# Both ends of the last norm stage reordered, six projections' bias rows made later

## The edit

The bias products and foldings numbered 2, 3 and 4 (`bsum`, and slots 0 of l1's group and 1 to 5) move from norm steps 3 and 4 to behind the second projection of z2; the bias addition on GpSimd is cut in two, its second part and the splitting of `bsum` moved behind the mean subtraction, and the three copies to `BB` moved from behind the first gate of z2 to behind the last. At the front of the last norm stage the activation table is loaded before the first `z_copy` instead of behind the last, and the last two channels of the last einsum result go to bank 3 and are copied by VectorE. At its end the minimum of piece 7 is made on ScalarE (as a Relu of the negative), pieces 6 and 7 are added to x on VectorE in four parts by channels, and each pair of transposes waits for its quarter.

```diff
--- before.py
+++ after.py
@@ -111,10 +111,10 @@
         PIECES = 2
         NZ = 16
         pair_bank = [2, 6, 4, 0]
-        cen_bank = [0, 1, 5, 0, 1, 5, 6, 7, 4, 1, 5, 6, 7, 4, 1, 5]
+        cen_bank = [0, 1, 5, 7, 4, 0, 6, 7, 4, 1, 5, 6, 7, 4, 1, 5]
         proj_bank = [6, 7, 4, 5]
 
-        BIASES = [(6, 8, 6, 0), (8, 10, 6, 256), (0, 1, 7, 0), (5, 6, 7, 128), (1, 5, 4, 0)]
+        BIASES = [(6, 8, 6, 0), (8, 10, 6, 256), (0, 1, 2, 0), (5, 6, 2, 128), (1, 5, 3, 0)]
         NORM = [1, 2, 3, 0, 0]
 
 
@@ -224,10 +224,16 @@
                 eng.wait_ge(s["t5c"], n + 1 - by_dve)
 
         def elu_exp(act, n):
+            if n == 7:
+
+                act.wait_ge(s["u5"], 8)
+                act.activation(um[:, n % 2, :], sig5[:, 16 * n:16 * n + 16, :].rearrange("p j c -> p (j c)"), ACT.Relu,
+                               scale=-1.0).then_inc(s["um5"], 1)
             act.wait_ge(s["um5"], n + 1)
             if n >= 2:
                 act.wait_ge(s["y5"], n - 1)
-            act.activation(ue[:, n % 2, :], um[:, n % 2, :], ACT.Exp).then_inc(s["ue5"], 1)
+            act.activation(ue[:, n % 2, :], um[:, n % 2, :], ACT.Exp, scale=-1.0 if n == 7 else 1.0)\
+                .then_inc(s["ue5"], 1)
 
         def elu_add(dve, n):
             U = sig5[:, 16 * n:16 * n + 16, :].rearrange("p j c -> p (j c)")
@@ -368,7 +374,7 @@
                 .then_inc(s["w_in"], 16)
             sp.wait_ge(s["side_set"], 3)
             sp.wait_ge(s["p_set"], 1)
-            sp.wait_ge(s["x2"], 8)
+            sp.wait_ge(s["x2"], 10)
             sp.dma_start(xrows.ap()[0:C * P, :].rearrange("(i c) w -> i (c w)", c=C),
                          XR[:].rearrange("p c w -> p (c w)")).then_inc(s["xr_out"], 16)
 
@@ -436,6 +442,17 @@
                 pool.tensor_scalar(brow[:, ZS - 1:NA, q, :], bb_[:, ZS - 1:NA, :], ident[:, q:q + 1], None,
                                    ALU.mult).then_inc(s["brow_set"], 1)
 
+            pool.wait_ge(s["rs_set"], 3)
+            pool.wait_ge(s["brow_set"], 2 * Q)
+            pool.tensor_tensor(RS[:, ZS:SLOTS], RS[:, ZS:SLOTS], brow[:, ZS - 1:NA], ALU.add).then_inc(s["rs_set"], 1)
+
+            for k in range(NCH):
+                d = slice(k * CH, (k + 1) * CH)
+                pool.wait_ge(s["amu"], 1)
+                pool.tensor_tensor(ZA[:, :, d], ZA[:, :, d], mu[:, d].unsqueeze(1).to_broadcast([P, C, CH]),
+                                   ALU.subtract).then_inc(s["acen"], 1)
+            pool.wait_ge(s["rs_set"], 6)
+            pool.tensor_tensor(RS[:, 1:ZS], RS[:, 1:ZS], brow[:, 0:ZS - 1], ALU.add).then_inc(s["rs_set"], 1)
             pool.wait_ge(s["bsum_set"], 1)
             pool.tensor_copy(bhi[:], bsum).then_inc(s["b_step"], 1)
             pool.wait_ge(s["b_step"], 1)
@@ -444,16 +461,6 @@
             pool.tensor_copy(bmid[:], bsum).then_inc(s["b_step"], 1)
             pool.wait_ge(s["b_step"], 3)
             pool.tensor_tensor(bsum, bsum, bmid[:], ALU.subtract).then_inc(s["b_step"], 1)
-
-            pool.wait_ge(s["rs_set"], 5)
-            pool.wait_ge(s["brow_set"], 2 * Q)
-            pool.tensor_tensor(RS[:, 1:SLOTS], RS[:, 1:SLOTS], brow, ALU.add).then_inc(s["rs_set"], 1)
-
-            for k in range(NCH):
-                d = slice(k * CH, (k + 1) * CH)
-                pool.wait_ge(s["amu"], 1)
-                pool.tensor_tensor(ZA[:, :, d], ZA[:, :, d], mu[:, d].unsqueeze(1).to_broadcast([P, C, CH]),
-                                   ALU.subtract).then_inc(s["acen"], 1)
             pool.wait_ge(s["acen"], NCH)
             pool.wait_ge(s["ars"], 2)
             pool.wait_ge(s["bb_set"], 3)
@@ -461,7 +468,7 @@
                 d = slice(k * CH, (k + 1) * CH)
                 pool.tensor_tensor(ZD[:, d, :], ZA[:, :, d].rearrange("p c j -> p j c"),
                                    rsd[:, d].unsqueeze(2).to_broadcast([P, CH, C]), ALU.mult).then_inc(s["anorm"], 1)
-            for n in range(7):
+            for n in range(6):
                 x_add(pool, n)
             pool.wait_ge(s["ein"], 8)
             pool.iota(count_r, pattern=[[1, P], [0, C]], base=0, channel_multiplier=0, **imp)\
@@ -535,13 +542,11 @@
 
             def centre(g):
                 pe.wait_ge(s[("z2a_in", "z2b_in", "z3a_in", "z3b_in")[g // 4]], 16)
-                if g == 7:
-                    pe.wait_ge(s["bsum_set"], 1)
-                if g in (6, 7, 8):
-
-                    pe.wait_ge(s["rs_set"], g - 3)
-                elif g > 2:
-                    pe.wait_ge(s["zn"], g - 2 if g < 6 else g - 4)
+                if g == 6:
+                    pe.wait_ge(s["rs_set"], 3)
+                used = [h for h in range(g) if cen_bank[h] == cen_bank[g]]
+                if used:
+                    pe.wait_ge(s["zn"], used[-1] + 1)
                 pe.matmul(bank[cen_bank[g]][:, :], cenz[:], Z23[:, g // 8, 4 * (g % 8):4 * (g % 8) + 4, :]
                           .rearrange("p i j -> p (i j)"), start=True, stop=True).then_inc(s["cenz"], 1)
 
@@ -581,8 +586,8 @@
                     .then_inc(s["varz"], 1)
                 if g < NZ - 2:
                     centre(g + 2)
-                if g in (2, 3, 4):
-                    bias_products(2 * g - 4, min(2 * g - 2, 5))
+                if g == 2:
+                    bias_products(0, 2)
                 if g >= NZ - 2:
                     channel_sum(4 * (g - NZ + 2), 4 * (g - NZ + 3))
 
@@ -596,7 +601,7 @@
                     pe.wait_ge(s["zn"], (12, 13, 14, 16)[m])
                 if m == 0:
                     pe.wait_ge(s["one_in"], 16 + before)
-                pe.wait_ge(s["rs_set"], 6)
+                pe.wait_ge(s["rs_set"], 4)
                 o = bank[proj_bank[m % 4]]
                 for h in range(2):
                     mm = pe.matmul(o[:, 256 * h:256 * h + 256], z[:, 2 * m + h, :],
@@ -618,6 +623,9 @@
 
             for m in range(16):
                 proj(Z2, "2", 6, m, 0)
+                if m == 1:
+                    pe.wait_ge(s["lnz"], NZ)
+                    bias_products(2, 5)
                 if m < 3:
                     channel_sum(*((8, 12), (12, Z1_ACT), (Z1_ACT, C))[m])
             for m in range(16):
@@ -647,7 +655,7 @@
                     pe.wait_ge(s["t1d"], 4)
                     pe.wait_ge(s["b1_set"], 1)
                     pe.wait_ge(s["wg_set"], 1)
-                pe.wait_ge(s["rs_set"], 6)
+                pe.wait_ge(s["rs_set"], 7)
                 for g in range(2):
                     d = slice(64 * g, 64 * g + 64)
                     mm = pe.matmul(bank[pair_bank[n % 4] + g].rearrange("p (q w) -> p q w", q=2)[:, :, 0:5 * C],
@@ -674,7 +682,7 @@
                         pe.wait_ge(s["einc"], n - 3)
                     for v in range(4):
                         c = 4 * n + v
-                        o = bank[4 + n % 4][:, v * P:(v + 1) * P]
+                        o = bank[3 if c >= C - 2 else 4 + n % 4][:, v * P:(v + 1) * P]
                         pe.matmul(o, p2T[:, c, :], z12[:, c, :], start=True, stop=False)
                         mm = pe.matmul(o, ZDf[:, c * P:(c + 1) * P], p3T[:, c, :], start=False, stop=True)
                     mm.then_inc(s["ein"], 1)
@@ -685,6 +693,7 @@
                     t5_copied(pe, n - 1)
                 else:
                     pe.wait_ge(s["einc"], 8)
+                    pe.wait_ge(s["tzd"], 5)
                 for v in range(4):
                     mm = pe.transpose(bank[0][:, v * P:(v + 1) * P],
                                       Zt[:, 16 * n + 4 * v:16 * n + 4 * v + 4, :].rearrange("p j c -> p (j c)"),
@@ -724,7 +733,7 @@
             busy_work(pe, 6)
 
             for n in range(8):
-                pe.wait_ge(s["x2"], 8)
+                pe.wait_ge(s["x2"], 7 + n // 2)
                 if n >= 2:
                     pe.wait_ge(s["txlc"], n - 1)
                 for v in range(4):
@@ -875,12 +884,16 @@
 
             def z_copy(n):
                 act.wait_ge(s["ein"], n + 1)
-                act.activation(Zt[:, :, 4 * n:4 * n + 4].rearrange("p j c -> p c j"),
-                               bank[4 + n % 4][:, :].rearrange("p (c j) -> p c j", c=4), ACT.Copy).then_inc(s["einc"], 1)
+                w = 2 if n == 7 else 4
+                act.activation(Zt[:, :, 4 * n:4 * n + w].rearrange("p j c -> p c j"),
+                               bank[4 + n % 4][:, 0:w * P].rearrange("p (c j) -> p c j", c=w), ACT.Copy)\
+                    .then_inc(s["einc"], 1)
 
             for n in range(-2, 8):
                 if n < 6 and n % 2 == 0:
                     tz_copy(n + 2)
+                if n == 0:
+                    act.preload_act_table_set("natural_log_exp_and_others")
                 if n >= 0:
                     z_copy(n)
             def t5_copy(n):
@@ -903,7 +916,6 @@
                 act.activation(sd[:, n % 2, :], bank[4 + n % 2][:, :], ACT.Ln, bias=epsc[:, 0:1]).then_inc(s["ln5"], 1)
                 act.wait_ge(s["ln5"], n + 1)
```

(40 more changed lines are left out.)

## What the kernel has to compute

```python
# x: (1, 32, 128, 128); z1 = _ln_c(x); z2, z3 inputs of the same shape
a  = ln1(z1); b_ = ln2(z2); c = ln3(z3)            # norms over the 32 channels
z12 = lin(a, l1) * sigmoid(lin(a, g1));  z13 = lin(a, l2) * sigmoid(lin(a, g2))
p2  = lin(b_, l3) * sigmoid(lin(b_, g3)); p3  = lin(c, l4) * sigmoid(lin(c, g4))
z = einsum('bikc,bkjc->bijc', p2, z12) + einsum('bikc,bjkc->bjic', p3, z13)
z = sigmoid(lin(a, g5)) * lin(ln5(z), l5)          # the last norm stage
x = x + transpose(elu(z))
# then rows of 128: t = t + top-2-of-8 expert FFN(layernorm(t)), exact gelu
```

## Where the time went without the edit

| | |
|---|---|
| time before, median of 3 runs | 362.05 us (360.92 to 363.0) |
| the profiled execution's own time | 359.22 us |
| its span in the trace | 357.5 us |
| mean granted TensorE clock | 0.946 |

### Profiler output for the unedited kernel

How to read it: one execution, slowest core, us unless ns; L and a number is a source line. 1 busy time by engine, 2 the same in 40 slices (tenths; PEclk the granted TensorE clock), 3 DMA queues, 4 the chain that set the end, 5 groups by cost and what they waited for, 6 DMA issues and landing times.

```text
span 357.5 us, 7183 instructions
## 1 busy us (share of the span) xinstructions
PE 306.9 (86%) x2135; PEld 259.2 (73%) x2135; DVE 242.1 (68%) x641; ACT 220.0 (62%) x394; POOL 161.3 (45%) x176
## 2 busy tenths in 40 slices
PE   6999899799989799875033999999997999999991
PEld 4444697586779666542022999999997999999991
DVE  5677926557951037897891478877876778878871
ACT  1789929857955678634031578878774556656650
POOL 3180046460000003571014777777777777644542
PEclk9999999999999999999555699999999999999997
DMA  7780196000000390000042222222336437720010
GB/s 243 243 318 8 52 336 198 0 0 3 1 2 2 116 329 26 0 1 2 2 201 72 55 71 72 77 71 72 72 114 187 132 95 226 193 66 26 31 34 6
DMA packets 21086, 33.53 MB, mean 94 GB/s; under 512 B 5094, under 2 KB 14987, under 8 KB 20410
## 3 DMA queue, kind: packets, MB, share of 16 engines
q1 hardware_dynamic: 16282, 23.99, 21.6%
q0 software_dynamic: 4256, 9.08, 8.6%
q10 hardware_dynamic: 512, 0.00, 0.1%
HBM read 19.14 MB, written 14.99 MB: 95 GB/s over the span
## 4 chain that ended last, share of the span: by engine, by line
PE 61%; DVE 18%; ACT 8%; issue 6%; DMA 3%; POOL 2%; POOLq 0%; DVEq 0%; SPq 0%; ACTq 0%
PE bank L772 17%; PE bank L781 17%; DVE Z L1110 5%; PE bank L602 4%; PE bank L765 2%; PE bank L679 2%; PE bank L678 2%; PE bank L699 2%; PE bank L545 2%; DVE ZA L211 2%; POOL brows L512 2%; PE bank L706 2%; ACT sd L809 1%; PE bank L753 1%; PE bank L572 1%
## 5 line engine op out<-in xcount | busy, mean ns | idle before, releaser
L781 PE MATMUL bank<-Z,p2T 128*128 x608 | 82.4, 279 | 0.8 <-ACT p2T L943 0.6
L772 PE MATMUL bank<-xgT,p2T 128*128 128x128 f32 x608 | 82.7, 280 | 0.1
L943 ACT ACTIVATE p2T<-p2T 128x512 f32<-128x512 f32 x76 | 47.9, 630 | 51.1 <-DVE p2T L1303 50.3
L772 PEld LDWEIGHTS bank<-xgT,p2T 128*128 128x128 f32 x608 | 75.6, 195 | 0.4 <-issue 0.4
L781 PEld LDWEIGHTS bank<-Z,p2T 128*128 128x128 f32 x608 | 74.5, 193 | 1.5 <-issue 1.4
L1303 DVE TENSOR_TENSOR p2T<-bank,b1T 128x512 f32<-128x512 f32 x76 | 52.6, 692 | 11.6 <-PE bank L772 5.0
L949 ACT ACTIVATE p2T<-Z 128x512 f32 x76 | 46.6, 614 | 0.0
L240 POOL TENSOR_TENSOR XR<-XR,ZA 128x512 f32<-128x512 f32 x7 | 10.7, 1526 | 67.8 <-DVE ZA L235 67.8
L503 POOL DMA_INDIRECT ZA<-xrows,idx x31 | 29.8, 961 | 18.7 <-DVE idx L1289 9.5
L517 POOL DMA_INDIRECT out<-ZA x29 | 28.5, 982 | 21.6 <-DVE ZA L1318 19.8
L512 POOL DMA_INDIRECT brows<-ZA x31 | 31.0, 1001 | 9.4 <-issue 8.5
(11 more groups left out here) (242 smaller groups left out, 531.7 us busy)
## 6 DMA issues: line engine op xcount, KB each, us to landing
brows<-blank SPq DMA_DIRECT2D x1, 5016.0 KB
Z<-in_z SPq DMA_DIRECT2D x4, 1024.0 KB, 8.9
ZA<-brows SPq DMA_DIRECT2D x29, 132.0 KB, 2.3
xrows<-XR SPq DMA_DIRECT2D x1, 2176.0 KB, 6.5
Z<-in_w SPq DMA_DIRECT2D x1, 2048.0 KB, 9.2
ZB<-brows SPq DMA_DIRECT2D x9, 132.0 KB, 2.2
b2s<-in_b SPq DMA_DIRECT2D x1, 512.0 KB, 8.9
ZA<-xrows,idx POOLq DMA_INDIRECT x31, 2.6
```

Source lines behind the costliest of these rows:

```text
L772: mm = pe.matmul(bank[2 + n % 2][:, k * P:(k + 1) * P], w1t[:, n % 2, k * P:(k + 1) * P], xgT[:, n % 2, :], start=True, stop=True)
L781: mm = pe.matmul(bank[6 + n % 2][:, 0:P], hg[:, n % 2, k * P:(k + 1) * P], w2s[:, bass.ds(e * F + k * P, P)], start=(k == 0), stop=(k == K ...
L943: act.activation(hg[:, n % 2, :], hs[:, n % 2, :], ACT.Gelu).then_inc(s["fge"], 1)
```

## Timing with the edit

Change in run time: -0.94%.

The changed kernel takes 357.62 us, the median of 9 runs (356.96 to 360.58), against 361.93 us of 9 runs of the kernel before beside it. The ratio is 0.9906, with a 95% interval of 0.9887 to 0.9926, which is 3.4 us less (2.7 to 4.1). The two medians themselves are 4.3 us apart, a ratio of 0.9881; where a gain is given with an interval, it goes by the ratio of 0.9906. The profiled execution took 357.51 us with a span of 355.7 us.

The account below looks back on a forecast made before the run. The prediction took the change to act at three places on the chain that ends last, each bound by something else: 1.0 us (bias), 1.0 (front) and 1.1 (end), sum 3.1 us, so 359.0 us, range 357.2 to 360.9.

Parts of the forecast that it names:

- The bias rows: Norm steps: bias products off TensorE's chain save about 1.3 us, hidden before the channel sum; `BB` copies return 0.3; counted 1.0 us.
- The front: Front of last norm stage: split copy and moved table load each save about half a microsecond before `T5`; counted 1.0 us.
- The end: End of last norm stage: first transposes start when the six unread matmuls end, not after VectorE's addition; 1.1 us.
- The statistics: VectorE's statistics at the stage's end start later by four additions, estimated at 2.2 us, but have some slack.
- The rival: GpSimd's iota delays VectorE's elu and additions; with bias products unhidden and `BB` copies in the way, 362.7 us; no separate chance.

## Review

### Why the prediction was right, and which terms were mis-sized

The forecast was 359.0 us, 3.1 us less; measured was 357.62 us, 3.4 us less (2.7 to 4.1) by the ratio, 4.3 us by the medians. The main cause is the last norm stage: with its end alone changed the kernel took 359.02 us against 361.38 (2.4 us less, 1.4 to 3.3), with its front alone 359.71 us (1.4 us less, 0.6 to 2.1). The bias rows alone gave 361.13 us, which is no measurable gain (between 1.1 us less and 0.9 more). That the sum came out near is in part luck: one of its three terms was too large, and the other two measured above what was counted (2.4 us for 1.1 and 1.4 for 1.0).

- **The bias rows, counted at 1.0 us: this term was too large.** The prediction took the two bias steps of 0.44 and 0.86 us off the chain in the norm steps and set 0.3 us against them for three small copies ahead of the last variance. The products did fit into TensorE's wait ahead of the channel sum. But with the steps shorter, TensorE ran into the transfer of the third input and waited 0.46 us for it (0.61 us with the bias rows alone changed), a wait that the trace before does not have. From then on the landing of that input set the pace: z1's rsqrt came 43.5 us after it in both kernels, whatever had been won before. And the copies cost 0.4 us: from the copy of z1's mean to the rsqrt it is 17.3 us with them and 16.9 without. Between the traces of the kernel before and the changed one, 0.70 us were left at the mean's copy and 0.29 at the rsqrt. The rsqrt stood at 66.10 us there and at 65.56 with the bias rows alone changed, against 66.12 to 66.76 in five traces with the old rows. The time of the bias rows alone would not exclude 1.0 us by itself; the traces show what was lost. With the copies put behind the second gate of z3 and the input loaded in smaller parts, the wait was gone and the rsqrt came 1.44 us earlier than in the changed kernel, which is both causes together; the copies by themselves show in the stretch from the mean's copy, 16.92 us again. That kernel took 357.55 us, no less than the changed one within the intervals.
- **The front, counted at 1.0 us: right in its mechanism, 0.85 us from z1's rsqrt to the first `T5` copy.** The last copy's half took 0.68 us instead of 1.02, and the transposes started 0.81 us after it had begun instead of 1.07, so the split brought about 0.26 us, half of what was counted. Without the load the `T5` copy started 0.66 us behind the start of the transposes instead of 1.26, which is 0.60 us. The table load of 1.28 us went into a wait of 1.19 us for TensorE that nearly covered it: the copy behind it started at 105.29 us, 0.12 us later against its einsum than before, and the next copy waited for TensorE again. The Trainium skill ("ScalarE: Activation LUTs", section "What ACT_TABLE_LOAD costs") gives about 1.28 us for the load and about 1.38 us more for a drain. The trace agrees with the load, but shows no drain, and the measurement decides: ahead of the change the next activation started at 122.48 us, 0.01 us behind the load's end. The measured 1.4 us of this part are more than 0.85, with 0.85 in the interval. In two of four traces with the old front TensorE's clock fell to 1.2 GHz behind the waits of 1.11 and 1.25 us, which cost 1.3 to 1.5 us of the stage (29.58 and 29.77 us instead of 28.25); in the three traces with the new front, with waits of 0.85 and 0.69 us, it stayed at 2.4. A gain from keeping the clock was not foreseen, and is likely but not shown: with one unread matmul in each of the two waits and nothing moved, the trace kept the clock, and the kernel took 360.91 against 361.40 us, a ratio of 0.9986 (0.9964 to 1.0008). The clock averaged over a whole execution was 0.945 or more in 9 of 10 runs with the front alone changed, in 5 of 12 with the waits filled, and in 10 of 68 with both ends as before; such an average does not tell where the clock fell.
- **The end, counted at 1.1 us: right in its mechanism, too small.** The prediction said that the transposes would start when the six unread matmuls end, and no sooner. The first quarter of the sum was there at 153.74 us (153.13 and 0.61), and the transposes began at 154.73 without a wait, right behind the unread matmuls. From the start of these matmuls it is 5.15 us instead of 6.48, 1.33 us less. Another 0.3 us or so are won in the routing (39.2 to 39.4 us from the transposes to the first expert matmul, against 39.6 to 39.8 in the traces with the old end of the stage); most of it is a pause of VectorE at the weights of the softmax, of 0.46 us at a product in two traces with the old end and of 0.17 at the sum behind it in the other three, which no trace with the new end has and whose cause was not found. The rest of the 2.4 us is within the interval; a higher clock may be part of it, as 5 of 10 runs with the end alone changed had an average of 0.945 or more.
- **The statistics had slack, as forecast:** with additions of 2.18 us, estimated at 2.2, the statistics were folded at 162.74 us, and ScalarE took them up at 163.51 (before, at 164.59 and 166.05).
- **The rival, that GpSimd's iota holds VectorE up and the time becomes 362.7 us, fell.** (That price was not added up from terms.) Of the two last elu steps, 2.22 us together, the first took 1.62 us beside GpSimd's addition, and the second 0.68 beside the iota, as much as one takes with GpSimd idle. Before, too, GpSimd's addition had held up only one of the two, for 2.04 of their 2.81 us, and not both, as the prediction read it. The four additions took 0.61 to 0.63 us each beside the iota; what they take without it no run shows. The Trainium skill ("SBUF — State Buffer", section "SBUF: two separate sides") says that a VectorE instruction with two SBUF inputs and a GpSimd instruction lock each other out, but only where GpSimd's reads SBUF too. By that rule the iota, which reads nothing, leaves VectorE alone, and the trace agrees both ways, with 0.68 and 1.62 us.

In the traces of the kernel before and the changed one, 2.9 us at the first expert matmul became 1.8 at the end. At least part of that comes from this pair: the kernel before, traced again, had a span of 359.5 instead of 357.5 us. From the first expert matmul to the end the eight traces of all these kernels take from 160.6 to 163.3 us without any edit there, with a wait of 2.0 to 3.7 us in the middle for rows scattered by GpSimd, and a lower clock behind it in all but one. Which of these a kernel gets was not settled.

### What to carry to other kernels

A step taken off the chain is worth only as much as the next thing behind it allows: before counting it, ask when the data of the following step land and what small work now stands ahead of the next link (here a transfer and three copies of 0.2 us left 0.29 of 1.3 us in the pair of traces). Work that must be done somewhere is best put where its engine waits for another, as the table load and the bias products were. And where one execution's trace and the median disagree, trace the unchanged kernel again before explaining the difference.

### What was not expected of the hardware

Waits of TensorE of 1.11 and 1.25 us with 0.66 us of work between them were followed by the lower clock in two of four executions (in one of them 0.81 and 0.76 in the two stretches of 4 us from 120 us), and not in the other two, which ran the same code in this stage up to there. An iota of 4.18 us on GpSimd cost the VectorE step with two SBUF inputs beside it nothing (0.68 us, as with GpSimd idle), while an addition of 1.52 us held one up by about 0.9 us (1.62 instead of 0.68).
